# Two-layer gated cross-attention kernel: batch loops written out, three-operation threshold on GpSimd, early exp table

## What was changed

All three loops are written out, so every turn has instructions of its own and semaphore values that are constants. In layer 0, `cut` had four operations with one threshold each (below the threshold: times the lowest float) and one addition over four heads. It now subtracts the threshold, broadcast over the keys, from all four heads at once, turns negative differences into the lowest float with one operation over 480 elements, and adds as before. A semaphore and its wait order the first two operations. ScalarE takes one exponential of a 128x1 tile right behind the last GELU of a turn, which loads the table for exp there.

```diff
+        warm = sb("warm", [P, 1])
...
+        below, pen_done, cut_done = sig("below", STEPS), sig("pen_done", STEPS), sig("cut_done", STEPS)
...
         def turns(eng, turn):                     # layer 0
             turn(0, None, 1)
-            with eng.Fori(0, B - 2) as c:
+            for c in range(B - 2):
                 turn(c + 1, c, c + 2)
             turn(B - 1, B - 2, None)
             turn(None, B - 1, None)
...
-                    for j in range(HG):
-                        ins = nc.gpsimd.tensor_scalar(ex[i % 2][:, j, :], sc[i % NSC][:, j, :],
-                                                      top2[i % NSC][:, j, TOP - 9:TOP - 8], LOWEST, ALU.is_lt, ALU.mult)
-                    ins.then_inc(pen_done.sem, 1)
+                    cut_at = top2[i % NSC][:, :, TOP - 9:TOP - 8].to_broadcast([P, HG, KEYS])
+                    nc.gpsimd.tensor_tensor(ex[i % 2][:], sc[i % NSC][:], cut_at, ALU.subtract).then_inc(below.sem, 1)
+                    wait(pool, below, b, i + 1)
+                    nc.gpsimd.tensor_scalar(ex[i % 2][:], ex[i % 2][:], 0.0, LOWEST, ALU.is_lt, ALU.mult).then_inc(pen_done.sem, 1)
                     wait(pool, pen_done, b, i + 1)
                     nc.gpsimd.tensor_tensor(ex[i % 2][:], ex[i % 2][:], sc[i % NSC][:], ALU.add).then_inc(cut_done.sem, 1)
...
                         if k == NM:
                             hidden_high(c, NM - 1)
+                            nc.scalar.activation(warm[:], half[:], ACT.Exp)
...
         def turns(eng, turn):                     # layer 1
             turn(0, None)
-            with eng.Fori(0, B - 1) as c:
+            for c in range(B - 1):
                 turn(c + 1, c)
             turn(None, B - 1)
...
             load(0)                               # layer 1, loads and stores
-            with sp.Fori(0, B - 1) as b:
+            for b in range(B - 1):
                 wait(sp, res1, b, NT)
                 load(b + 1)
                 store(b)
```

More of the change, by code:

```diff
@@ L213, in layer0 @@
         rstd_done = sig("rstd_done", 2 * NT)
-        pen_done, cut_done = sig("pen_done", STEPS), sig("cut_done", STEPS)
+        below, pen_done, cut_done = sig("below", STEPS), sig("pen_done", STEPS), sig("cut_done", STEPS)
         x_out = sig("x_out", 16)
@@ L284, in _ @@
         def _(pool):
-            prime(pool, [rstd_done, pen_done, cut_done])
+            prime(pool, [rstd_done, below, pen_done, cut_done])
             for dst, src in ((gates[:, 0:2], io["g_xattn"]), (gates[:, 2:4], io["g_ffn"]),):
```

## The computation

```python
# x: (8, 512, 512), ctx: (8, 120, 512); layer 0 has 16 heads of 32, layer 1 has 16 heads of 64 (+64 rotary)
def L0_xattn(query, key, value, ...):
    q, k, v = (projections with bias, split into 16 heads of 32)
    rel = einsum('bhqd,bhkd->bhqk', q, k) * scale
    threshold = top_k(rel, 12)[0][..., -1:]            # 10% of 120 keys
    attn = softmax(where(rel < threshold, -inf, rel))
    return (attn @ v, heads joined) @ Wo.T + bo
def L0_ffn(x, w1, b1, w2, b2):                         # one expert for each batch item
    return gelu(x @ w1 + b1) @ w2 + b2
def L1_xattn(q, kv, seg_id, ...):                      # low-rank queries and keys, rotary part, windowed mask
    ...
def L1_ffn(x, ...):                                    # ternary weights, relu squared, low-rank side path
    ...
x = x + tanh(g_xattn[0]) * L0_xattn(layernorm(x), ctx, ctx, ...)
x = x + tanh(g_ffn[0])   * L0_ffn(layernorm(x), ...)
x = x + tanh(g_xattn[1]) * L1_xattn(layernorm(x), ctx, itok, ...)
x = x + tanh(g_ffn[1])   * L1_ffn(layernorm(x), ...)
```

## The kernel as it stood

| | |
|---|---|
| median of 3 runs | 3133.64 us (3131.85 to 3140.19) |
| the profiled execution: its own time, its span | 3128.73 us, 3126.9 us |
| busy: PE, DVE, ACT, POOL | 2645.9 (85%), 1857.2 (59%), 1372.0 (44%), 891.7 (29%) us |
| mean granted TensorE clock, share of full speed | 0.929 |
| chain that ended last | PE 24%, issue 17%, POOL 5%, DVE 4%, ACT 2% |
| layer 0: loads of x issued in its looped turns | 164.3 to 986.0 us, six, 164.3 us apart on average |
| layer 0: the same load in the next, written-out turn | 1149.0 us, 163.0 us later |
| layer 1: its first load of an item, and the seven in its loop | 1517.5 us; 1655.6 to 2844.4 us, 198.1 us apart |
| PE busy in layer 0's turns, in layer 1's looped turns | 151 to 153 of 164 us; 167 to 174 of 198 us |

### Profiler output for the unedited kernel

One profiled execution on the slowest core, in us unless ns is written; L12 is line 12 of the kernel. 1 busy time (PEld: TensorE's weight loads), 2 busy tenths in 40 slices (PEclk: granted clock), 3 DMA queues, 4 the chain that ended last, 5 costly groups with the idle time before them and its releaser, 6 DMA issues.

```text
span 3126.9 us, 47807 instructions
## 1 busy us (share of the span) xinstructions
PE 2645.9 (85%) x15456; PEld 1482.0 (47%) x15456; DVE 1857.2 (59%) x4726; ACT 1372.0 (44%) x3155; POOL 891.7 (29%) x1108
## 2 busy tenths in 40 slices
PE   3799998999999999991598879888798888987888
PEld 1545454555545454540364544634446345454453
DVE  4667685858676767534374654745547455474462
ACT  2556564746464647435443323423234232332332
POOL 1707071625343443400130311303113021130220
PEclk8699999999999999995699999999999998998999
DMA  2030303122221313135000000000000000000000
GB/s 81 1 124 16 128 26 102 52 94 59 84 70 65 88 54 96 46 97 188 17 1 17 14 18 14 1 18 14 18 6 9 18 14 18 1 15 18 14 1 14
DMA packets 67008, 135.42 MB, mean 43 GB/s; under 512 B 8137, under 2 KB 9161, under 8 KB 64688
## 3 DMA queue, kind: packets, MB, share of 16 engines
q1 hardware_dynamic: 62032, 123.23, 12.3%
q10 hardware_dynamic: 4224, 8.39, 0.7%
q0 software_dynamic: 480, 0.34, 0.1%
HBM read 106.77 MB, written 16.78 MB: 40 GB/s over the span
## 4 chain that ended last, share of the span: by engine, by line
PE 24%; issue 17%; POOL 5%; DVE 4%; ACT 2%; POOLq 0%; DMA 0%; DVEq 0%
PE l_bS L1466 2%; PE l_bW L1467 2%; PE l_bW L1466 2%; PE l_bS L1467 1%; POOL l_qk L1215 1%; POOL l_qk L1216 1%; PE l_bT L1391 1%; PE l_bW L1371 1%; POOL l_ex L1242 1%; PE l_bW L1372 1%; PE l_bW L1373 1%; DVE l_stat L1623 1%; PE l_bO L1573 1%; PE l_bU L1482 1%; PE l_bT L1371 1%
## 5 line engine op out<-in xcount | busy, mean ns | idle before, releaser
L319 POOL TENSOR_SCALAR ex<-sc,top 128x120 f32<-128x120 f32 x512 | 357.4, 714 | 366.4 <-DVE top L764 326.3
L413 ACT ACTIVATE ex<-ex,nb 128x120 f32<-128x120 f32 x512 | 195.7, 383 | 76.1 <-POOL ex L323 73.9
L1242 POOL TENSOR_TENSOR l_ex<-l_sc,l_smax 128x480 f32<-128x480 f32 x128 | 126.3, 986 | 332.2 <-DVE l_smax L1784 331.2
L480 PE MATMUL bM<-w2xh,hxh 128*128 128x512 f16 x512 | 200.9, 392 | 0.0
L481 PE MATMUL bM<-w2xl,hxh 128*128 128x512 f16 x512 | 200.7, 392 | 0.0
L482 PE MATMUL bM<-w2xh,hxl 128*128 128x512 f16 x512 | 199.9, 390 | 0.0
L1319 ACT ACTIVATE l_qkth<-l_bT 128x512 f16<-128x512 f32 x128 | 76.4, 597 | 273.5 <-PE l_bT L1514 273.5
L1206 POOL TENSOR_TENSOR l_rstd<-l_vare,l_half 128x1 f32<-128x1 f32 x64 | 41.4, 647 | 492.2 <-DVE l_vare L1627 492.2
L323 POOL TENSOR_TENSOR ex<-ex,sc 128x480 f32<-128x480 f32 x128 | 155.8, 1217 | 10.7
L311 POOL TENSOR_TENSOR rstd<-vare,half 128x1 f32<-128x1 f32 x64 | 42.1, 658 | 368.2 <-DVE vare L679 368.2
L559 PE MATMUL bP<-ident,ex 128*120 128x128 f32 x512 | 85.1, 293 | 59.3 <-ACT ex L413 29.7
(11 more groups left out here) (416 smaller groups left out, 8002.6 us busy)
## 6 DMA issues: line engine op xcount, KB each, us to landing
w1r<-w SPq DMA_DIRECT2D x128, 256.0 KB, 2.7
w2r<-w SPq DMA_DIRECT2D x128, 256.0 KB, 2.7
xin<-x SPq DMA_DIRECT2D x8, 1024.0 KB, 5.7
xb<-xr SPq DMA_DIRECT2D x8, 1024.0 KB, 4.8
mid<-xb ACTq DMA_DIRECT2D x8, 1024.0 KB, 4.8
l_xin<-mid SPq DMA_DIRECT2D x8, 1024.0 KB, 5.8
out<-l_xo SPq DMA_DIRECT2D x8, 1024.0 KB, 4.3
l_xo<-L_ffn_w_fc SPq DMA_DIRECT2D x2, 1024.0 KB, 6.3
```

Of the source, the lines that this page charges most:

```text
L319: ins = nc.gpsimd.tensor_scalar(ex[i % 2][:, j, :], sc[i % NSC][:, j, :], top2[i % NSC][:, j, TOP - 9:TOP - 8], LOWEST, ALU.is_lt, ALU.mult)
L413: ins = nc.scalar.activation(ex[i % 2][:, j, :], ex[i % 2][:, j, :], ACT.Exp, bias=nb[:, i % 2, j:j + 1], scale=EXP0, accum_out=rsum[:, i ...
L480: mm(out, lhs(0), rhs(0), start=(k == 0), stop=False)
L1242: nc.gpsimd.tensor_tensor(ex[s % 3][:], sc[s % 2][:], smax[:, s % 2, :].unsqueeze(2).to_broadcast([P, HG, KEYS]), ALU.subtract)\
```

## Timing with the edit

The edit saved 0.53% of the run time.

| | before | after |
|---|---|---|
| median | 3136.99 us (3125.89 to 3149.48, 20 runs) | 3120.70 us (3101.84 to 3136.96, 20 runs) |
| ratio to before | | 0.9947 (95%: 0.9927 to 0.9967) |
| profiled span, its granted clock | 3126.9 us, 0.929 | 3113.8 us, 0.923 |
| instructions | 47807 | 44176 |
| busy: PE, DVE, ACT, POOL | 2645.9, 1857.2, 1372.0, 891.7 us | 2669.6, 1835.0, 1370.9, 909.1 us |

The kernel is faster by 0.53%, 16 us, where 90 us were forecast, and outside the range. In the two profiles all of it comes in layer 1; layer 0 ends 2.4 us later. Ratios in this document go by those runs of a kernel that lie within 1.5% of its fastest, which left out seven of twelve runs of the kernel with layer 1's loops alone and none of any other.

The account below looks back on a forecast made before the run. The prediction took TensorE's program to bound both layers, with only its idle time to be won. Its terms, 48 + 14 + 8 + 20 = 90 us, gave 3044 us, between 3005 and 3090 us.

Parts of the forecast that it names:

- Layer 1's loop: Layer 1 turn boundaries: writing the loop out saves 6.8 us at each of seven, about 48 us.
- slow matmuls: Layer 1, behind each boundary: about eight matmuls at twice the 0.21 us pace, 1.7 us more to be won.
- Shorter hops from constant semaphore values: Layer 1: constants in place of computed semaphore values shorten hops between engines, 2 us a turn, 14 us in all.
- Layer 0's loop: Layer 0 turn boundaries, mostly covered: written-out turn 163.0 us against looped 164.3 us, about 8 us over six boundaries.
- The threshold: Layer 0's cut on GpSimd: a step falls from 4.07 to 3.3 us, 100 us less GpSimd time over 128 steps.
- The comparison over 480 elements: Layer 0's cut on GpSimd: this operation, not seen before, was put at about 1.0 us.
- 2.9 us if time grew with elements: Strongest way to the other side: layer 0's cut step takes 5.2 us, ending near 3160 us; chance of slower 0.03.
- off the path: Layer 0, GpSimd: nearly all its saved time does not count, since it waits 326 us for VectorE's top values.
- The early table: Layer 0, exp table loaded earlier: with a faster first cut, about 2.5 us of TensorE's waits a turn, 20 us over eight.
- a faster first cut: Layer 0, first cut of a turn: with the earlier exp table, about 2.5 us a turn, 20 us over eight.

## Afterwards

### Why the prediction was wrong

The direction was right and the size was not: 90 us were forecast, 16 us were measured. To compare kernels whose clocks differ, the parts are given here as clocked time, the span times the mean granted clock, taken from runs that change one part alone. The main cause is in two halves. First, the change took away 32.8 us of clocked time (2905.6 to 2872.8 us), which is 35 us at the clock of before, not 90. The loops alone, written out with nothing else changed, are worth 42 us (the kernel took 3104 us), and the new threshold, forecast as a gain, took 9.9 us of that back (the full change took 3121 us). Second, TensorE's mean clock fell from 0.9262 to 0.9212 over the runs, which cost 17 us.

- **Layer 1's loop, forecast 48 us: measured 26.4 us of clocked time.** The forecast took 5.13 us of idle time and 1.7 us of slow matmuls from one boundary and multiplied by seven. The idle time did go, but it stood at six boundaries only, 28.7 us in all, since nothing is lost where the loop is entered. The granted clock in it was 0.50 to 0.54, so it is only about 15 us of clocked time. The slow matmuls were put at 1.7 us a boundary to be won, and none were: TensorE still waits 2.8 us for a normalised tile just ahead of the boundary, its clock is at the lower level behind it, and five of the seven boundaries have ten slow matmuls where they had eight to ten. The mechanism of the idle time was right: with 33.1 us of it put back by hand, 27.3 us of clocked time came back. At its granted clock of 0.50 to 0.54 that idle time is itself only some 17 us, and what makes up the rest, some 10 us, stays open.
- **Shorter hops from constant semaphore values, forecast 14 us: about 6 us.** This was an estimate with no row behind it. TensorE's waits for `l_qk` in layer 1 fell from 43.7 to 37.2 us, the single ones mostly by 0.14 us, and stayed at 37.3 us with the idle time put back. These 6 us are part of the 26.4 us above.
- **Layer 0's loop, forecast 8 us: 13 to 16 us of clocked time,** by two differences of runs. The forecast compared one written-out turn of 163.0 us with looped turns of 164.3 us on average, without dividing out their clocks. ScalarE stood idle 6.3 to 6.5 us at each of five boundaries, which delayed a weight split that TensorE needs; TensorE's waits for it, 11.3 us, are gone.
- **The threshold, forecast a gain: it cost 9.9 us** of clocked time, by the run with the old threshold put back (3106 us). Two steps failed. The comparison over 480 elements was put at about 1.0 us without a row for it and takes 1.84 us; between the 714 ns of 120 elements and 2.9 us if time grew with elements, the middle was nearer than the favourable end. And GpSimd was read as off the path, from 326 us of waiting for VectorE. The count beside that figure is nine: it waits about once a turn, up to 43 us. Within the sixteen steps of a turn it never waits for VectorE, and where it runs without a stop a step takes 3.95 us before and 4.14 us after.
- **The early table, forecast with a faster first cut as 20 us: nothing** that can be told apart, 0.7 us of clocked time. The load of 1.28 us did leave the first step, and TensorE's wait there fell from 24.2 to 15.3 us; the following waits rose from 27.0 to 36.0 us. The Trainium skill, ScalarE: Activation LUTs, What ACT_TABLE_LOAD costs, gives 1283 ns for the load; the trace agrees. That the steps behind are paced by GpSimd is the likely reason, and not tested by itself.
- **The clock was not in the sum.** The forecast priced each removed wait in time at a fixed clock. Before, the runs' mean clock was 0.9262; with the change it was 0.9212; with TensorE's idle time put back it was 0.9264 again. What the clock does to a single run is twice the whole gain: from 3101.8 us to 3137.0 us for the same kernel.

The sum by parts is -26.4 (layer 1's loops), -15.6 (layer 0's loop), -0.7 (table), +9.9 (threshold): -32.8 us of clocked time. It closes by construction, since layer 0's loop is what the others leave. That the fall of the clock follows from less idle time in layer 1 is suggested by the kernel with idle time put back, not shown: with layer 0's part alone and layer 1 looped the mean clock was 0.9293, above before. Why the same stretch of a turn keeps the full clock in one turn and loses it in the next stays open.

### What to carry to other kernels

Compare variants by span times granted clock where TensorE binds the kernel and its clock wanders; the product of one kernel held within 2 to 3 us (standard deviation) here while its time moved by 35 us. Multiply the cost of a jump back by the jumps, one fewer than the loop's turns. Read the count beside a total wait before calling an engine idle: one wait of 40 us a turn is no slack for the steps between. Find the time of a wide operation before merging small ones into it. Before hiding a latency at the head of a chain, look at what sets the pace behind it: here 8.9 us of waits saved at the head came back as 9.0 us of waits further on.

### What the runs showed of the hardware

- Where a loop jumped back, TensorE stood idle 4.4 to 5.3 us with no releaser in layer 1 (1072 matmuls a turn), and ScalarE 6.3 to 6.5 us in layer 0; where the loop was entered, TensorE stood idle 0.16 us. The Trainium skill, Advanced Engine Details and Errata, Control Flow Timing, gives about 0.1 us for a compare-and-branch; the measured idle time is some fifty times that, so for a body of this size the branch alone does not price the jump. DMA packets of the kind "instruction" start in each of these idle times, and none at TensorE's seven boundaries of the written-out kernel.
- In the written-out program TensorE's waits for a tile of GpSimd were mostly 0.14 us shorter than in the loop.
- On GpSimd, a comparison-and-multiply over 128x480 in float32 with constants took 1837 ns, the one over 128x120 with a threshold for each partition 714 ns, a subtraction with a broadcast operand over 128x480 1029 ns and an addition of two full tiles 1307 ns (1217 ns in the kernel before): the operation with one tensor operand is the slowest. The Trainium skill, GPSIMD Engine Reference, Elementwise — side-by-side cycle accounting, has about 2.6 cycles for an element of a two-operand operation, 1040 ns for 480 at 1.2 GHz by our estimate; the 1029 ns agree. The comparison, which has one tensor operand and no figure there, took 1.8 times that.
- Written out, a turn of layer 1 at a granted clock of 0.93 took 198.0 us and at 0.96 took 191.0 us, with the same 1072 matmuls: a few stretches at the lower level move a turn by more than the loop's boundary did.
